# Layer 3's attention probabilities transposed by VectorE in 32x32 blocks and moved across partitions by DMA

## What was changed

For the four heads VectorE transposes the 32x32 blocks of each row tile of Zb into a new tile S; then four DMAs from SyncE, one for each group of 32 partitions, move the blocks of S to the partitions of ptb that they belong to. The product reads ptb in runs of 32 elements. Zb has one buffer in place of two. The output attention (h = 4) keeps its TensorE transposes. The orders of turns of all five engines are new.

```diff
@@ constants
+Q = 32
+G4 = P // Q
@@ back_stages
-        s += [("ptrans", h), ("zbc", h)]
+        s += [("turn", h), ("zbc", h)]
@@ TURNS
-    "sp": "1f 1e",
+    "sp": "3b 1e 1f 1b",
...
@@ tiles
-        ptb = sb("ptb", [P, T, N])
+        ptb = sb("ptb", [P, G4, T, T, Q])
-        Z = {p: sb(f"Z{p}", [P, 2, T, N]) for p in "fb"}
+        Z = {"f": sb("Zf", [P, 2, T, N]), "b": sb("Zb", [P, T, N])}
+        S = sb("S", [P, G4, T, T, Q])
@@
+        def turned(b, h, t):
+            return s_blocks, T * (H3 * b + h) + t + 1
+        def moved(b, h):
+            return s_moved, 16 * G4 * (H3 * b + h + 1)
@@ sync
+                    if stage == "turn":
+                        if h > 0 or later(b):
+                            before = jobs["b", b if h else b - 1, "attn", h - 1 if h else H3, K - 1]
+                            sp.wait_ge(before.full, before.count)
+                        sp.wait_ge(*turned(b, h, T - 1))
+                        for a in range(G4):
+                            sp.dma_start(ptb[:, a].rearrange("p t j r -> p (t j r)"),
+                                         S[Q * a:Q * (a + 1)].rearrange("p c t j r -> p (c t j r)")
+                                         ).then_inc(s_moved, 16)
+                        yield
@@ tensor, attn
+                if part == "b" and h < H3:
+                    pe.wait_ge(*moved(b, h))
...
-                    for t in (T - 2, T - 1):
-                        drained(jobs[part, b, "ptrans", h, t])
...
                             last = pe.matmul(job.bank[:, :], whb[:, h % 2, j, k * P:(k + 1) * P],
-                                             pt(part, h)[:, j, :], start=j == 0, stop=j == T - 1)
+                                             ptb[:, :, :, j, :].rearrange("p a t r -> p t a r"),
+                                             start=j == 0, stop=j == T - 1)
@@ scalar, leaky
-                if part == "b" and h >= 2:
-                    before = jobs["b", b, "ptrans", h - 2, T - 1]
-                    act.wait_ge(before.full, before.count)
...
                 for t in range(T):
...
+                    if part == "b" and h > 0:
+                        act.wait_ge(*turned(b, h - 1, t))
+                    elif part == "b" and later(b):
+                        before = jobs["b", b - 1, "ptrans", 4, t]
+                        act.wait_ge(before.full, before.count)
@@ vector
+                    elif stage == "turn":
+                        for t in range(T):
+                            if t == 0 and (h > 0 or later(b)):
+                                dve.wait_ge(s_moved, 16 * G4 * (H3 * b + h))
+                            dve.wait_ge(probs["b"].sem, probs["b"].at(b, T * h + t + 1))
+                            dve.transpose(S[:, :, t].rearrange("p c j r -> p j c r"),
+                                          Z["b"][:, t].rearrange("p (j s c) -> p j c s", j=T, c=G4)).then_inc(s_blocks, 1)
+                            yield
+                        yield from recip("b", h, b)
```

More of the change, by code:

```diff
@@ L229, in graph_layers @@
         added = {p: Count(sem(f"{p}_added"), 1) for p in "afbe"}
+        s_blocks, s_moved = sem("blocks_turned"), sem("blocks_moved")
         spread = Count(sem("spread"), K)
@@ L252, in zbuf @@
         def zbuf(part, h):
-            return Z[part][:, which(part, h)]
+            return Z["b"] if part == "b" else Z["f"][:, which(part, h)]
         def zround(q):
@@ L258, in pt @@
         def pt(part, h):
-            return ptb[:, :, :] if part == "b" else ptf[:, which(part, h)]
+            return (ptb[:, :, :, :, :].rearrange("p a t j r -> p (a t j r)").rearrange("p (j n) -> p j n", j=T)
+                    if part == "b" else ptf[:, which(part, h)])
+        def turned(b, h, t):
+            return s_blocks, T * (H3 * b + h) + t + 1
+        def moved(b, h):
+            return s_moved, 16 * G4 * (H3 * b + h + 1)
         def turned_by_vector(t):
@@ L292, in _ @@
         def _(sp):
-            zb = Z["b"][:, :, :, :].rearrange("p a t n -> p (a t n)")
+            zb = Z["b"][:, :, :].rearrange("p t n -> p (t n)")
             hts = ht[:, :, :].rearrange("p k n -> p (k n)")
@@ L650, in leaky @@
                 z, job = zbuf(part, h), jobs[part, b, "fbc", h, 0]
-                if part == "b" and h >= 2:
-                    before = jobs["b", b, "ptrans", h - 2, T - 1]
-                    act.wait_ge(before.full, before.count)
[L655 to L658, removed]
+                if part == "f":
                     before = jobs["f", b, "turn", ROUNDS - 2, HG - 1]
```

## The computation

```python
def _gat_heads(x, adj, W, a):
    Wh = jnp.einsum('bnf,hfo->bhno', x, W)
    f1 = jnp.einsum('bhno,ho->bhn', Wh, a[:, :O])
    f2 = jnp.einsum('bhno,ho->bhn', Wh, a[:, O:])
    e = f1[:, :, :, None] + f2[:, :, None, :]
    e = jnp.where(e > 0, e, LEAKY_ALPHA * e)
    e = jnp.where(adj[None, None] > 0, e, NEG_INF)
    attn = jax.nn.softmax(e, axis=-1)
    return jnp.einsum('bhnm,bhmo->bhno', attn, Wh)
h = jax.nn.elu(_gat_heads(enc_inputs, adj, W_heads, a_heads))      # four heads
h = jnp.transpose(h, (0, 2, 1, 3)).reshape(B, N, -1)
out = jax.nn.elu(_gat_heads(h, adj, W_out[None], a_out[None])[:, 0])
```

## Baseline

| | before |
|---|---|
| time, median of 3 runs | 2754.9 us |
| profiled execution, its own time | 2756.59 us |
| profiled execution, span | 2754.8 us |
| granted TensorE clock, mean | 0.978 |
| TensorE busy | 2582.3 us (94%) |
| VectorE busy | 1737.5 us (63%) |
| ScalarE busy | 1561.5 us (57%) |
| chain that ended last | PE 68%, DVE 17%, issue 11%, ACT 2% |

### Profiler output for the unedited kernel

How to read it: one execution, slowest core, us unless ns; L and a number is a source line. 1 busy time by engine, 2 the same in 40 slices (tenths; PEclk the granted TensorE clock), 3 DMA queues, 4 the chain that set the end, 5 groups by cost and what they waited for, 6 DMA issues and landing times.

```text
span 2754.8 us, 38203 instructions
## 1 busy us (share of the span) xinstructions
PE 2582.3 (94%) x13708; PEld 1797.9 (65%) x13708; DVE 1737.5 (63%) x4465; ACT 1561.5 (57%) x3493; POOL 251.1 (9%) x183
## 2 busy tenths in 40 slices
PE   7799999999999999999999999999999999999986
PEld 5556658576676766658576675766767576575654
DVE  4566675756757576675756757576575766757553
ACT  3456474654647466474664747466474664746451
POOL 0000100101110101100101010001100101010010
PEclk8899999999999999999999999999999999999998
DMA  4000000000000000000000000000000000000000
GB/s 136 1 8 1 8 1 8 9 1 16 1 8 9 8 9 1 16 1 9 9 1 16 1 8 9 8 8 1 16 1 8 8 1 16 1 8 1 8 1 15
DMA packets 10583, 27.49 MB, mean 10 GB/s; under 512 B 1696, under 2 KB 5024, under 8 KB 10016
## 3 DMA queue, kind: packets, MB, share of 16 engines
q1 hardware_dynamic: 10400, 25.05, 2.6%
HBM read 16.66 MB, written 8.39 MB: 9 GB/s over the span
## 4 chain that ended last, share of the span: by engine, by line
PE 68%; DVE 17%; issue 11%; ACT 2%; POOL 2%; DMA 0%; SPq 0%; DVEq 0%; POOLq 0%; ACTq 0%
PE x_ring L367 11%; PE b_ring L422 7%; PE b_ring L487 7%; PE b_ring L367 6%; PE s_ring L471 6%; PE b_ring L432 5%; PE b_ring L471 4%; PE s_ring L555 4%; PE s_ring L502 4%; DVE Zf L854 4%; PE s_ring L422 3%; DVE Zb L836 3%; PE s_ring L527 3%; PE s_ring L566 2%; PE x_ring L566 2%
## 5 line engine op out<-in xcount | busy, mean ns | idle before, releaser
L487 PE MATMUL b_ring<-ptb,whb 128*128 128x512 f32 x1024 | 461.9, 597 | 0.3 <-ACT rzbb L644 0.3
L367 PEld LDWEIGHTS x_ring<-ident,Zf 128*128 128x128 f32 x2560 | 290.1, 142 | 174.6 <-issue 87.2
L689 ACT ACTIVATE Zf<-Zf,GQ 128x512 f32<-128x512 f32 x512 | 366.6, 719 | 32.6 <-DVE GQ L854 31.6
L854 DVE CUSTOM_DVE_ANT_0 Zf<-s_ring,mask 128x512 f32<-128x512 f32 x512 | 337.8, 682 | 59.4 <-PE s_ring L502 59.4
L367 PE MATMUL x_ring<-ident,Zf 128*128 128x128 f32 x2560 | 356.5, 278 | 17.0 <-DVE ptf L825 9.1
L487 PEld LDWEIGHTS b_ring<-ptb,whb 128*128 128x128 f32 x1024 | 185.8, 190 | 220.8 <-issue 216.9
L422 PE MATMUL b_ring<-W,xtb 128*128 128x258 f32 x1024 | 267.1, 401 | 48.8 <-DVE pre L912 34.9
L836 DVE CUSTOM_DVE_ANT_0 Zb<-Zb,mask 128x512 f32<-128x512 f32 x320 | 242.4, 784 | 90.7 <-ACT Zb L670 90.7
L422 PEld LDWEIGHTS b_ring<-W,xtb 128*128 128x128 f32 x1024 | 195.2, 199 | 109.5 <-DVE pre L912 47.9
L678 ACT ACTIVATE Zb<-Zb,Gb 128x512 f32<-128x512 f32 x320 | 228.4, 718 | 64.3 <-DVE Gb L836 64.2
L644 ACT ACTIVATE ptf<-x_ring 128x512 f32<-128x512 f32 x352 | 205.9, 594 | 84.1 <-PE x_ring L367 82.1
(11 more groups left out here) (125 smaller groups left out, 3776.8 us busy)
## 6 DMA issues: line engine op xcount, KB each, us to landing
x_in<-x_dram SPq DMA_DIRECT2D x16, 512.0 KB, 3.5
out_dram<-ob SPq DMA_DIRECT2D x16, 512.0 KB, 2.6
W<-w_dram SPq DMA_DIRECT2D x2, 1024.0 KB, 11.8
Zb<-adj_dram SPq DMA_DIRECT2D x1, 1024.0 KB, 6.4
ht<-w3t_dram SPq DMA_DIRECT2D x1, 1024.0 KB, 7.1
ht<-w4t_dram SPq DMA_DIRECT2D x1, 1024.0 KB, 9.6
FF<-f_dram SPq DMA_DIRECT2D x2, 256.0 KB, 7.7
pre<-w2t_dram SPq DMA_DIRECT2D x1, 256.0 KB, 7.6
```

The lines of the kernel that those rows point to most:

```text
L367: return pe.transpose(job.bank[:, col:col + width], src, ident[:, :])
L487: last = pe.matmul(job.bank[:, :], whb[:, h % 2, j, k * P:(k + 1) * P], pt(part, h)[:, j, :], start=j == 0, stop=j == T - 1)
L689: act.activation(z, z, ACT.Exp, bias=GQ[:, q % 2, g:g + 1], scale=-1.0, accum_out=zs1[:, t, HG * m + g:HG * m + g + 1]).then_inc(probs["f" ...
L854: dve.tensor_tensor_reduce(zround(q)[:, g, :], job.bank[:, :], mask[:, t, :], -SCALE, 3e38, ALU.add, ALU.min, GQ[:, q % 2, g:g + 1]).then_ ...
```

## A guess before measuring

The prediction took TensorE to bound the kernel where the change acts: 135 us off over 15 graphs, 23 and 12 back, 100 net, giving 2655 us, range 2605 to 2735, with a 0.80 chance of faster by over 0.2%.

## On the chip

Change in run time: +6.9%.

The kernel takes 2949.3 us after the change (median of 4 runs, 2938.95 to 2952.06) against 2754.9 us before (median of 4 runs): a ratio of 1.0695, 95% interval 1.068 to 1.0709, so 7% slower.

What follows compares the result with a forecast made beforehand.

Steps and rivals of the forecast that it cites:

- a gain of 135 us over fifteen graphs: TensorE's removed transposes in layer 3's first four heads: 9.0 us per graph over 15 graphs, 135 us off.
- 35 us for transposes and moves together: Costs set against the gain: 23 us over 15 graphs, at 1.5 per graph, and 12 us in the last graph.
- TensorE bounds the kernel, and removing 1,024 of its transposes takes 144 us off.: Layer 3's first four heads: TensorE busy 152.88 of 160 us; 1,024 transposes at 141 ns, 144 us, 9.0 per graph.
- A head needs 6 to 9 us from the last transpose to its first product.: Moves of 1 MB per head: 6 to 9 us, reckoned from one load of that size landing in 6.4 us.
- The other graphs' work fills that, but for 1.5 us per graph, VectorE's load included.: Steady part: other graphs' work can fill the moves' latency; 1.5 us per graph still shows, 23 over 15 graphs.
- VectorE's block transposes cost what a 128x512 copy does, 685 ns.: 256 added VectorE transposes at 685 ns: 175 us, net 131, or 8.2 per graph; VectorE stays below TensorE.
- The last graph adds some 12 us.: Last graph, without layer 1 or 2 work beside it: its 9 us mostly don't count, four moves partly bare, 12 us.
- The way to the other side: a slower product from reading ptb in runs of 32 elements.: Product at L487, 1,024 matmuls, 461.9 us busy: a third more would be 154 us, for about 2809 us.

## Afterwards

### Why the prediction was wrong

The prediction was 2655 us, faster than the 2754.9 us of before; the kernel took 2949.3 us. The main cause is the 1 MB of moves that each head now waits for, at a place in TensorE's fixed order that has less work in front of it than the moves last. TensorE waited 143 us for them, in 56 of 64 heads. With the moves left out the kernel took 2782.0 us, so they cost 167 us; with all transposes and one move of four issued it took 2796.5 us, and with four moves of a quarter of the bytes each 2797.5 us. With the transposes left out as well it took 2715.2 us (one run). So the 194 us of loss are 40 us gained by the work that left TensorE, 67 us lost by VectorE's transposes and 167 us lost by the moves. The forecast had a gain of 135 us over fifteen graphs against 35 us for transposes and moves together.

- **TensorE bounds the kernel, and removing 1,024 of its transposes takes 144 us off.** The first half held, the size did not: with the same orders of turns and neither transposes nor moves the kernel was 40 us faster than before. The 141 ns of one transpose were busy time, which holds a tail that overlaps the next instruction; from start to start they took 109 ns, an estimated 111 us in all, and TensorE's busy time fell by 104 us. Then its idle time rose by 63 us. The granted clock was 0.976 against 0.978, so it had little part in that. The new orders came with the change, and no run separated them from the shorter work of TensorE, which leaves less to wait behind.
- **A head needs 6 to 9 us from the last transpose to its first product.** Right in size: 7.2 to 8.7 us, with a median of 7.4. The way to it was partly luck: it was taken from one load of 1 MB that landed in 6.4 us, while here SyncE issued four moves in some 4.2 us and each landed 4.7 us after its own issue (median).
- **The other graphs' work fills that, but for 1.5 us per graph, VectorE's load included.** This is the step that failed. A fixed order does not take whatever work is ready; it has a set amount ahead of the product. The run without moves shows how much: 4.5, 4.6, 5.1 and 7.2 us after the last transpose in the four heads of a graph. Moves of 7.4 us stand out by 2 to 3 us in three of them, and TensorE waited 123 us over the first fifteen graphs, 8.2 per graph. The busy time of TensorE was 54 us higher than with one move of four (2545.8 against 2491.9 us) for the same instructions, as the granted clock was 0.955 against 0.968. With the 136 us less of waits for moves that is 190 us; 153 us of them show in the time, because with the wait for the moves gone TensorE meets others later: it then waits 49 us for VectorE's result pre before a projection. The waits for the moves alone don't explain the lower clock: with block transposes of half the width 108 us of them were left, and TensorE's busy time was 2500.3 us at 0.967. Which gaps cost the clock stays open.
- **VectorE's block transposes cost what a 128x512 copy does, 685 ns.** Mis-sized: 1098 ns, so 1.6 times as much. At half the width they took 638 ns. VectorE had room for the load (it is busy 65% of the span), but the chain of each head grew. The transposes cost 67 us where no moves followed, and 38 of these went away when only the reciprocal of the softmax sums was taken ahead of the last transpose. With the moves in place, transposes of half the width took 127 us off (2822.3 us), so that the two costs depend on each other.
- **The last graph adds some 12 us.** Too low: the product waited 20.5 us for the moves there. Without moves TensorE reached the products of that graph's heads 4.5, 2.0, 2.0 and 1.0 us after the last transpose, so that there was less room than in the other graphs. The clock was lower too: in the last 170 us TensorE was busy for 103 us at a granted clock of 0.80, where before it had been 135.60 us at 0.92. With only one move of four the last 170 us still show 0.81, so most of the fall in clock there is not the moves.
- **The way to the other side: a slower product from reading ptb in runs of 32 elements.** It did not happen. Where nothing delays them the product's instructions take 592 ns as before, and the rise of the mean to 666 ns came from the clock: with one move of four and the same runs of 32 it was 605 ns. The outcome was slower, but through the moves and transposes, which the forecast had priced at 35 us in all.

The Trainium skill, "DMA: Bandwidth & Descriptors", section "Anatomy of one DMA — SWDGE (gpsimd) path", fits a DMA from GpSimd as about 2.0 us fixed plus its bytes at 436 GB/s. By that fit an estimate for 1 MB in one piece is 4.4 us, for 256 KB 2.6 us and for 64 KB 2.2 us. These moves were issued by SyncE between partitions of SBUF. A single move of 256 KB landed 3.5 us after its issue, longer than the estimate; four in a row landed 4.7 us after each issue, and the product followed a median of 7.4 us after the last transpose. Moves of 64 KB landed in 2.1 us, as the fit has it.

### What to carry to other kernels

Before work leaves a busy engine for a path with latency, measure how long after its last input the consumer is reached in the order as it stands, head by head, and compare that with the latency: the excess is idle time in every repetition, whatever the busy shares say. Here the three heads with 4.5 to 5.1 us of room for moves of 7.4 us gave 132 of the 143 us of waits. A slower clock can come on top: the changed kernel's TensorE was busy for 54 us more than with one move of four, though not in every kernel that waited. When a slow operation is put on an engine with a fixed order, look at what small result stands behind it that another engine needs, and take that first.

### What the runs showed of the hardware

- VectorE's transpose of f32 in 32x32 blocks took 1082 ns (median) for 128x512 and 636 ns for 128x256, that is 1.74 ns per column; the source was read at every fourth element, and no run here tells whether that matters. The Trainium skill, "Vector Engine (DVE) Microarchitecture Reference", section "3.8 The reshape front-end and per-opcode configuration", says of the TRANSPOSE mode that it sustains one element per cycle per lane. At the 0.96 GHz that the Trainium skill, "VectorE: DVE Perf Modes", section "Specifications", gives, that is an estimate of 1.04 ns per column; the trace does not agree for this form.
- The issue of four DMAs in a row by SyncE took 4.2 us with 256 KB each and 2.5 us with 64 KB each (medians of 64 heads), for 128 pieces either way. The first two of four took 0.54 and 0.61 us in both kernels; the third and fourth took 1.23 and 1.66 us with the large moves and 0.60 us each with the small ones. So only the later issues became longer; the pieces were of 2 KB and 512 bytes, and why they do so stays open.
- TensorE's busy time overstates what a group of short instructions costs: eight 128x128 transposes were busy for 1.04 us, and the next matmul started 0.87 us after the first of them.
- With 13% of the DMA engines' time in use by moves within SBUF, neither TensorE's product (592 ns median), nor VectorE's copies (685 and 686 ns mean) nor ScalarE's copies (594 and 591 ns) became slower.
